# Four PSUM banks in one circle, score maxima as threads of their own, x loaded first, two rounds unrolled

### What does this kernel compute?

```python
def attention(q, k, v, mask):                       # layers sa (self) and ca (cross)
    scores = jnp.einsum('bhqd,bhkd->bhqk', q, k) / jnp.sqrt(jnp.float32(HD))
    scores = scores * mask - 10000.0 * (1.0 - mask)
    probs = jax.nn.softmax(scores, axis=-1)
    return jnp.einsum('bhqk,bhkd->bhqd', probs, v)
# la: x = keys and queries over [x, context] with a key mask; ga: scores + additive mask, grouped heads
# between the layers: layer norms, residual sums, two MLPs of 1024 hidden features
def step(s, rkvw):                                  # last block, over 256 steps, 32 heads of 8
    r_t, k_t, v_t, w_t = rkvw
    a = k_t[..., :, None] * v_t[..., None, :]
    out = jnp.einsum('bhi,bhij->bhj', r_t, u * a + s)
    s = a + w_t[..., :, None] * s
    return (s, out)
```

### Which lines change?

Five things are changed together; the arithmetic on the data is the same.

1. `psA` and `psL` (two banks each) become `psS`, four banks used in a circle, in the order in which PE comes to `A` tiles and `psL` tiles alike. A tile waits for the use four back.
2. The maxima steps of a layer (`A`, `m`, `M`, `F`) leave the stream's list and form a second thread of the stream. A thread may run ahead of the main one as far as its data allow.
3. Each engine gets its own order of the four threads (`a` to `d`: stream 0 main, stream 0 maxima, stream 1 main, stream 1 maxima), a long list of turns for both rounds.
4. The hardware loops go: both rounds are unrolled, waits compare with constants, nothing waits at the round's end, and `x` of the next round is loaded at step `r12`, once its buffer is free.
5. At the start, `x` of both sequences is loaded ahead of the other inputs, `w_qkv` is loaded at once, and the other early weights and constants wait until `x` has landed or later; the preparation of the shared mask moves behind the first projections. Later weights are loaded once their last reader's tile is complete.

`PARTS` is 1 for all layers, so a layer is not cut in parts. The strings of turns are left out below.

```diff
-MAXIMA = [[f"A{a}.{i}" for i in range(TILES[a])] + [f"m{a}", f"M{a}", f"F{a}"] for a in range(4)]
-STEPS = [*PROJECT[0], *MAXIMA[0], *PROBS[0], *FINISH[0],
...
-TURNS = (
-    3, 2, 2, 1, 1, 1, 1, 3, 1, 1, 1, 1, 17, 1, 1, 1, 2, 1, 1, 2, 1, 1, 3, 2, 1, 1, 1, 1, 1, 1, 1, 2, 1, 1, 3, 2, 2,
...
+MAIN = [*PROJECT[0], *PROBS[0], *FINISH[0],
...
+MAXIMA = [step for a in range(4) for step in maxima_steps(a)]
+THREADS = [(s, kind) for s in range(STREAMS) for kind in ("main", "maxima")]
...
+def schedule(turns):
+
+    lists = {"main": MAIN, "maxima": MAXIMA}
+    steps = [[(s, it, name) for it in range(ROUNDS) for name in lists[kind]] for s, kind in THREADS]
+    order, at = [], [0] * len(THREADS)
+    for turn in turns.split():
+        t, n = "abcd".index(turn[0]), int(turn[1:])
+        order += steps[t][at[t]:at[t] + n]
+        at[t] += n
...
+ORDER = {e: schedule(TURNS[e]) for e in ENGINES}
...
+def bank_use(step):
+    return [("max",) + at for at in max_tile(step)] + [("lin", n) for n in LIN_STEPS.get(step, "").split()[::2]]
+
+
+BANKS = 4
+USE = numbered("PE", bank_use)
...
-        psA = [ctx.enter_context(nc.psum_tensor(f"psA{i}", [P, 512], F32)) for i in range(2)]
+        psS = [ctx.enter_context(nc.psum_tensor(f"psS{i}", [P, 512], F32)) for i in range(BANKS)]
...
-        psL = [ctx.enter_context(nc.psum_tensor(f"psL{i}", [P, 512], F32)) for i in range(2)]
...
+        def bank_before(*use):
+
+            k = USE[use]
+            return [USE_AT[k - BANKS]] if k >= BANKS else []
...
+            load_x(0, batches[0])
             sp.dma_start(ident[:, :], arg["ident"]).then_inc(w_first.sem, 16)
+            load_x(0, batches[1])
             sp.dma_start(pvec[:, :], arg["pvec"]).then_inc(w_first.sem, 16)
...
+                if it + 1 < ROUNDS:
+                    yield "r12"
+                    sp.wait_ge(lin_dve.sem, LIN_OUT[z.s, it, "wo"])
+                    load_x(it + 1, z)
...
-            with sp.Fori(0, B // STREAMS) as it:
-                sp.wait_ge(dve_iter.sem, dve_iter.at(it, 1))
-                in_order(batch, it)
+            in_order("SP", batch, maxima)
...
-            pool.wait_ge(w_first.sem, 2 * 16)
-            load(0, 0)
-            for n in KEEP:
-                pool.dma_start(W[n], arg["W_" + n].rearrange("(c p) m -> p c m", p=P)).then_inc(w_keep.sem, 16)
...
+            load_first("w_qkv")
+            pool.wait_ge(batches[1].x_in.sem, 16)
+            for n in PLACES[0][0][1:]:
+                load_first(n)
...
+            def replace(it, place, use, last_read):
+
+                pool.wait_ge(lin_full.sem, max(LIN_N[s, it, last_read] for s in range(STREAMS)) + 1)
+                load(place, use)
...
+                released(bank_before(z.s, it, "lin", n) + ([(z.s, it, "lin", after)] if after else []))
+                return bank(z.s, it, "lin", n)
...
+                        released(bank_before(z.s, it, "max", a, p, i))
+                        t = bank(z.s, it, "max", a, p, i)
...
-            with pe.Fori(0, B // STREAMS) as it:
-                pe.wait_ge(dve_iter.sem, dve_iter.at(it, 1))
-                pe.wait_ge(act_iter.sem, act_iter.at(it, 1))
-                in_order(batch, it)
+            in_order("PE", batch, maxima)
...
             act.wait_ge(w_first.sem, 2 * 16)
-            act.wait_ge(w_smask.sem, 2 * 16)
...
-            with dve.Fori(0, B // STREAMS) as it:
-                links[0] = 0
-                in_order(batch, it)
-                for z in batches:
-                    dve.wait_ge(z.out_st.sem, z.out_st.at(it, 1))
...
+            in_order("DVE", batch, maxima)
```

More of the change, by code:

```diff
@@ L79, with maxima_steps @@
     + ["r12", "r13", "r14", "r15"]
-STEPS = [*PROJECT[0], *MAXIMA[0], *PROBS[0], *FINISH[0],
-         *PROJECT[1], *MAXIMA[1], *PROBS[1], *FINISH[1], *HIDDEN[1],
-         *PROJECT[2], *MAXIMA[2], *PROBS[2], *FINISH[2], *HIDDEN[2],
-         *PROJECT[3], *MAXIMA[3], *PROBS[3], *FINISH[3], *SHIFT]
-TURNS = (
[10 rows of a table removed]
[L100 to L111, removed]
+MAIN = [*PROJECT[0], *PROBS[0], *FINISH[0],
+        *PROJECT[1], *PROBS[1], *FINISH[1], *HIDDEN[1],
+        *PROJECT[2], *PROBS[2], *FINISH[2], *HIDDEN[2],
+        *PROJECT[3], *PROBS[3], *FINISH[3], *SHIFT]
+AHEAD = 2
+def maxima_steps(a):
+    steps = []
+    for p in range(PARTS[a]):
+        tiles = [f"A{a}.{p}.{i}" for i in range(TILES[a])]
+        if p:
+            tiles[AHEAD:AHEAD] = [f"M{a}.{p - 1}", f"F{a}.{p - 1}"]
+        steps += tiles + [f"m{a}.{p}"]
+    return steps + [f"M{a}.{PARTS[a] - 1}", f"F{a}.{PARTS[a] - 1}"]
+MAXIMA = [step for a in range(4) for step in maxima_steps(a)]
+THREADS = [(s, kind) for s in range(STREAMS) for kind in ("main", "maxima")]
+ROUNDS = B // STREAMS
+ENGINES = ("PE", "ACT", "DVE", "POOL", "SP")
+TURNS = {
[14 rows of a table added]
+    "ACT": (
[14 rows of a table added]
+    "DVE": (
[13 rows of a table added]
+    "POOL": (
[24 rows of a table added]
+}
+def schedule(turns):
[6 more added lines that the diff above has]
+        at[t] += n
+    assert at == [len(x) for x in steps]
     return order
-ORDER = schedule()
+ORDER = {e: schedule(TURNS[e]) for e in ENGINES}
 PV = (("ln1_s", 2), ("ln1_b", 2), ("sbq", 2), ("sbk", 2), ("ln2_s", 2), ("ln2_b", 2), ("cbq", 2),
@@ L157, with lin_tiles @@
 }
[L158 to L161, removed]
+LIN_STEPS.update({f"M{a}.{p}": f"{att[0]}_m{p} d" for a, att in enumerate(ATT) for p in range(PARTS[a])})
+def lin_tiles(engine):
+    return [(s, it, n, by) for s, it, step in ORDER[engine]
+            for n, by in zip(*[iter(LIN_STEPS.get(step, "").split())] * 2)]
@@ new lines, with numbered, position @@
+LIN = lin_tiles("PE")
+LIN_N = {tile[:3]: i for i, tile in enumerate(LIN)}
+LIN_BY = {n: by for *_, n, by in LIN}
+LIN_OUT = {tile[:3]: i + 1 for e, by in (("ACT", "a"), ("DVE", "d"))
+           for i, tile in enumerate(t for t in lin_tiles(e) if t[3] == by)}
+def numbered(engine, events):
+    return {e: i for i, e in enumerate((s, it) + e for s, it, step in ORDER[engine] for e in events(step))}
+def position(step, kind):
+    return tuple(int(x) for x in step[1:].split(".")) if step[0] == kind and step.count(".") == (kind != "e") + 1 else None
@@ new lines, in max_tile, with raw_tile, raw_mul, exp_tile @@
+def max_tile(step):
+    at = position(step, "A")
+    return [at] if at else []
+def raw_tile(step):
+    at = position(step, "B")
+    return [at] if at and at[2] < TILES[at[0]] else []
+def raw_mul(step):
+    return [at for at in raw_tile(step) if LAG[at[0]]]
+def exp_tile(step):
+    at = position(step, "B")
+    return [at[:2] + (at[2] - LAG[at[0]],)] if at and at[2] >= LAG[at[0]] else []
+def new_run(step):
+    return [at[:2] + (at[2] // 4,) for at in exp_tile(step) if at[2] % 4 == 0]
+def pv_product(step):
+    if position(step, "e"):
+        return [position(step, "e") + (TILES[position(step, "e")[0]] // 4 - 1,)]
+    return [at[:2] + (at[2] // 4 - 1,) for at in exp_tile(step) if at[2] % 4 == 1 and at[2] >= 4]
@@ new lines, in runs_per_group, with new_group, copied_group @@
+def runs_per_group(a):
+    return ATT[a][4] // P // 2
+def new_group(step):
+    return [at[:2] + (at[2] // runs_per_group(at[0]),) for at in pv_product(step) if at[2] % runs_per_group(at[0]) == 0]
+def copied_group(step):
+    if position(step, "e"):
+        return [position(step, "e") + (HEADS[position(step, "e")[0]] // 4 - 1,)]
+    return [at[:2] + (at[2] // (4 * runs_per_group(at[0])) - 1,) for at in exp_tile(step)
+            if at[2] % (4 * runs_per_group(at[0])) == 3 and at[2] >= 4 * runs_per_group(at[0])]
@@ L162 @@
+GROUP, GROUP_DONE = numbered("PE", new_group), numbered("ACT", copied_group)
+B_AT, RUN_AT, GROUP_AT = ([*x] for x in (B_TILE, RUN, GROUP))
 LNS = 7
-DVE_LINKS = 185
-ACT_LINKS = 2
 RES = ("ao", "co", "mo", "lo", "no", "go")
@@ L299, in value_columns, with in_order, rounds @@
             return self.vau[:, o:o + 32]
[L301 to L308, removed]
+    def in_order(engine, main, maxima=None):
+        def rounds(program, z):
+            for it in range(ROUNDS):
+                for name in program(it, z):
+                    yield it, name
+        programs = {"main": main, "maxima": maxima}
+        steps = {(s, kind): rounds(programs[kind], batches[s]) for s, kind in THREADS if programs[kind]}
+        at = {thread: next(x) for thread, x in steps.items()}
+        for s, it, name in ORDER[engine]:
+            thread = (s, "maxima" if name[0] in "AmMF" else "main")
+            if at.get(thread) == (it, name):
+                at[thread] = next(steps[thread], None)
+        assert not any(at.values()), at
     with ctx:
@@ L355, in row, with bank, pt_tile, b_tile @@
             return rvec[:, RV_AT[name][0]:RV_AT[name][0] + RV_AT[name][1]]
-        def pt_tile(run, t):
-            o = (run % 2) * 2048 + t * 512
-            return pt[:, o:o + 512]
+        def bank(*use):
+            return psS[USE[use] % BANKS]
+        def bank_before(*use):
+            k = USE[use]
```

(158 more changed lines are left out.)

427 lines of the change are left out of this document (185 added, 242 removed), and 82 rows, old and new, of tables (LIN_STEPS, TURNS).

### Where does the old version spend its time?

One profiled execution on the slowest core, in us unless ns is written; L12 is line 12 of the kernel. 1 busy time (PEld: TensorE's weight loads), 2 busy tenths in 40 slices (PEclk: granted clock), 3 DMA queues, 4 the chain that ended last, 5 costly groups with the idle time before them and its releaser, 6 DMA issues.

```text
span 1310.0 us, 18631 instructions
## 1 busy us (share of the span) xinstructions
PE 982.9 (75%) x5552; PEld 602.0 (46%) x5552; DVE 858.1 (66%) x2452; ACT 438.6 (33%) x826; POOL 92.2 (7%) x117
## 2 busy tenths in 40 slices
PE   2596787878897687886655877788788886888866
PEld 2244444652466233665542444456325552336644
DVE  4878877357514867687649787763774257677884
ACT  1033136311661286310220332263126522852102
POOL 3001100110001100000010011001100020000000
PEclk9698898985998689997875988989769985869978
DMA  7604130383012400000045053104800223000000
GB/s 251 142 1 135 47 65 1 95 203 50 18 34 68 117 1 2 2 1 0 4 115 109 2 137 81 29 1 133 198 17 18 51 95 73 3 1 2 1 0 17
DMA packets 45764, 75.95 MB, mean 58 GB/s; under 512 B 5872, under 2 KB 36720, under 8 KB 43032
## 3 DMA queue, kind: packets, MB, share of 16 engines
q1 hardware_dynamic: 38624, 48.86, 17.2%
q0 software_dynamic: 6464, 23.73, 5.4%
q10 hardware_dynamic: 576, 2.13, 0.4%
HBM read 60.25 MB, written 14.25 MB: 57 GB/s over the span
## 4 chain that ended last, share of the span: by engine, by line
PE 41%; DVE 27%; issue 14%; DMA 10%; ACT 6%; SPq 1%; DVEq 1%; POOL 1%; ACTq 0%; POOLq 0%
PE psL L604 7%; PE psO L720 6%; PE psA L658 6%; DVE psA L1265 4%; PE psB L686 4%; PE psL L767 3%; DVE rmax L1265 3%; PE psL L611 3%; DVE stk L1471 3%; PE psB L700 3%; DVE psB L1299 3%; DMA stk<-scr_k0la 2%; PE psL L632 2%; PE psL L883 2%; DMA res<-in_x 2%
## 5 line engine op out<-in xcount | busy, mean ns | idle before, releaser
L1265 DVE CUSTOM_DVE_ANT_0 psA<-psA,pm 128x256 f32<-128x256 f32 (+1 forms) x512 | 239.3, 516 | 89.3 <-PE psA L658 82.4
L989 ACT ACTIVATE pt<-psB 128x512 f32<-128x512 f32 x320 | 186.8, 599 | 300.0 <-PE psB L704 203.8
L658 PE MATMUL psA<-stk 96*128 96x256 bf16 (+1 forms) x640 | 183.8, 373 | 107.0 <-DVE rmax L1265 71.0
L686 PE MATMUL psB<-stk 98*128 98x256 bf16 (+1 forms) x768 | 153.6, 302 | 23.4 <-DVE psB L1312 9.9
L658 PEld LDWEIGHTS psA<-stk 96*128 96x128 bf16 x640 | 56.9, 108 | 214.0 <-DVE rmax L1265 168.4
L604 PE MATMUL psL<-actT,place 128*128 128x256 f32 x448 | 127.1, 440 | 18.8 <-ACT actT L955 7.9
L720 PE MATMUL psO<-pt,pm 128*32 128x256 f32 x1536 | 116.6, 426 | 12.2 <-ACT oh L1007 8.0
L604 PEld LDWEIGHTS psL<-actT,place 128*128 128x128 f32 x448 | 97.0, 224 | 43.1 <-issue 18.4
L686 PEld LDWEIGHTS psB<-stk 98*128 98x128 bf16 (+1 forms) x768 | 69.1, 105 | 94.7 <-DVE psB L1312 23.0
L522 POOL TENSOR_TENSOR rstd<-veps,mhalf 128x2 f32<-128x2 f32 x28 | 19.7, 702 | 1022.5 <-DVE veps L1206 808.9
L1265 DVE DVE_READ_ACCUMULATOR2_ANT rmax<- 128x1 f32 x640 | 90.4, 141 | 0.0
(11 more groups left out here) (183 smaller groups left out, 1419.0 us busy)
## 6 DMA issues: line engine op xcount, KB each, us to landing
scr_q<-stk SPq DMA_DIRECT2D x16, 384.0 KB, 3.2
stk<-scr_q SPq DMA_DIRECT2D x16, 384.0 KB
stk<-scr_q SPq DMA_DIRECT2D x16, 256.0 KB
place<-in_W_w POOLq DMA_DIRECT2D x4, 1024.0 KB, 6.6
place<-in_W_m POOLq DMA_DIRECT2D x4, 1024.0 KB, 6.6
place<-in_W_w_qkv POOLq DMA_DIRECT2D x3, 768.0 KB, 4.6
stk<-scr_q SPq DMA_DIRECT2D x16, 128.0 KB
place<-in_W_w_kv POOLq DMA_DIRECT2D x3, 512.0 KB, 5.8
```

The costliest lines, as they stand in the source:

```text
L658: mm = pe.matmul(psA[n % 2][:, j * keys:j * keys + keys], qs[0:rows, h0 + j, qc * P:qc * P + P], ks[0:rows, (h0 + j) // per, :], start=Tru ...
L686: mm = pe.matmul(t[:, j * S:j * S + S], ks[0:full_rows, hh // per, c * P:c * P + P], qs[0:full_rows, hh, :], start=(j == 0 and mode != "ad ...
L989: act.activation(pt_tile(r, i % 4), psB[n % 3][:, :], ACT.Exp, bias=bias).then_inc(p_full.sem, 1)
L1265: ins = dve.tensor_tensor_reduce(t, t, madd, 1.0, NEG, ALU.add, ALU.max, z.rmax[:, qc * 32 + h0 + j:qc * 32 + h0 + j + 1])
```

### How long did it take before?

| | value |
|---|---|
| runs | 1314.37 us median (1307.45 to 1315.19) |
| profiled execution | 1311.8 us, span 1310.0 us |
| mean granted PE clock | 0.853 |
| PE busy | 982.9 us (75% of the span) |
| PE weight loads, beside the matmuls | 602.0 us (46%) |
| DVE busy | 858.1 us (66%) |
| ACT busy | 438.6 us (33%) |
| POOL busy | 92.2 us (7%) |
| instructions in the trace | 18631 |

### What happened to the run time?

Slower: a run takes 1.0% more time than it did.

The changed kernel took 1325.07 us (median of 6 runs, 1321.1 to 1330.1) against 1311.99 us before (6 runs); the ratio is 1.010, 95% interval 1.0078 to 1.0122. It is slower by one per cent. 1204 us were forecast.

The account below looks back on a forecast made before the run. No single engine was taken to bound the kernel: PE and DVE wait for each other in turn, plus single chains. Start 12 + boundary 28 + body 70 = 110 us, so 1314 - 110 = 1204 us, in 8 of 10 cases 1145 to 1265.

Parts of the forecast that it names:

- the change can only fill idle time: Whole kernel: PE work is unchanged and no instruction of the costly groups goes away, so only idle time can be filled.
- the 35 us in each round: Both rounds' body: four banks, maxima running ahead, an order for each engine and constant waits recover about 35 us each.
- The start: Kernel start: x loaded first lands some 12 us earlier and mask preparation leaves the way to first projections; 12 us gained.
- The round boundary: Between rounds: early x and no barrier let stream 0 start while stream 1 finishes; 28 us gained.
- The 38 us: Round boundary: 38.3 us from the last output's store to round two's first score tile, one chain with PE half idle.
- The body: Both rounds' body: PE idles 124 us of 570; about 35 us recovered in each round, 70 us together.
- The strongest way to the other side: Body: circle couples projections to maxima, ill-fitting fixed orders make engines wait; 30 us lost each round, 1330 us; slower: 0.04.

### Why was the prediction wrong?

The main cause of the outcome is the new order of work on the engines. With everything else of the change kept and only the old order put back, the kernel took 1267.6 us; with the new orders it took 1325.1 us: they cost 57.5 us and turned a gain of 47 us into a loss of 13.

How they cost it: at the end of a layer the changed orders do two things. They put stream 0's last steps (output projection, norm, next queries and keys) behind nearly all of stream 1's `B` tiles (the second pass over the scores); before, these steps were spread among them. And they put stream 0's next maxima (the first pass over the scores of its next layer) behind stream 1's whole end of the layer; before, these maxima ran during it. Here is the changed kernel's chain of waits (start us, us, what) from where stream 1's last `B` tiles end:

```profile
126.37 0.43 PE psB L914 x2
126.79 2.07 PE psS L809 x8
128.88 0.70 DVE res L1418
...
142.74 0.69 DVE res L1418
...
156.43 7.93 DMA scr_q<-stk
...
165.66 6.01 DMA scr_k1ca<-stk
```

The residual sum of stream 0 stands at 128.88 and that of stream 1 at 142.74, 14 us apart where they had been 42, and behind them both streams pass through norm, projection, splitting and the bounce through DRAM together, with no score tiles of the other to fill PE and DVE. Stream 0's next maxima start at 160.8 us, 18 us behind stream 1's sum; with the old order they start at 132.4, 10 us ahead of it (142.9). Between 130 and 160 us PE was busy 17.8 of 30 us in the changed kernel and 22.0 with the old order. With the old order everywhere, but the steps at the ends of the first two layers in the changed sequence (both the held steps and the late maxima), the kernel took 1307.7 us against 1267.6: 40 us. With the old order in just the first two layers and the hidden layer, the changed kernel took 1282.1 us, 43 us less. Moving only the held steps back among stream 1's tiles and leaving the maxima late did not help: 1346.4 us, 21 us more, with stream 0's maxima still 17 us behind stream 1's sum (168.5 and 151.7). The page on Perfetto Trace Analysis of the Trainium skill (section Optimization Strategy) has the rule behind it: where a kernel has regimes with different limits, performance may improve by interleaving them. This case's traces agree: where one stream's maxima start 10 us ahead of the other's residual sum the kernel took 1267.6 us, where they start 18 us behind it 1325.1. The distance between the two streams' sums alone does not order the times: 42, 14 and 33 us go with 1267.6, 1325.1 and 1346.4.

A second effect rides on the first. The mean granted clock is 0.866 with the old order, 0.825 with the new ones and 0.833 with the old order but the changed sequence at the ends of the first two layers, and PE is busy 994.3 instead of 955.6 us with the same 5552 matmuls, as more of them run at the lower of the two levels, 1.2 GHz: 1302 of them start there instead of 904, in 465 instead of 341 us at that level. Busy time of the changed kernel in steps of 10 us, behind the two residual sums (stretch, length, then busy us and instructions of PE, PEld, DVE, ACT, POOL, the granted clock, DMA share, GB/s):

```profile
140.00:150.00 10.00, 3.44 (x14) 2.41 (x15) 6.17 (x13) 1.44 (x3) 5.04 (x7) 0.89 0.76 192
150.00:160.00 10.00, 7.40 (x24) 5.77 (x22) 5.19 (x12) 1.68 (x4) 5.16 (x8) 0.77 1.03 248
160.00:170.00 10.00, 7.74 (x30) 2.15 (x30) 9.20 (x49) 0.00 (x0) 0.00 (x0) 0.57 0.82 207
```

PE first is busy 3.4 of 10 us, then the clock falls to 0.57, and the maxima that start at 160.8 us meet a slow PE. Maxima run at a low clock before the change, too (0.50 from 45 to 60 us), so these rows alone do not show which brought which. The Trainium skill (TensorE: Matmul & The Clock Gate, Part 1) says that the gate drops an idle TensorE to half its rate; these rows agree as far as they go, while no run here held the clock fixed, so how much of the 57.5 us is clock and how much is waiting was not separated.

Point by point, as the prediction put it:

- That no work of PE is changed and so "the change can only fill idle time": this is the step that failed, and with it the 35 us in each round that four banks, maxima ahead, new orders and constant waits were to recover together. The matmuls stayed, but the order that filled the idle time of before was replaced, and an order can open idle time and lower the clock as well as close it. The sum had a term for what five new orders would recover and none for what the old one was already giving.
- The start, 12 us from an x that lands 12 us earlier and from mask preparation out of the way: nothing in the changed kernel. Stream 1's x landed 16.5 us earlier, but stream 0's had landed at 7.5 us already, and its projections wait for weights until 20.3 us before and 21.7 after. The mask preparation left the time in which DVE waited for x (5.7 to 10.9 us) for 30.7 to 35.4 us, still ahead of the first maximum. The first maximum starts at 49.4 us against 49.7.
- The round boundary, 28 us from an early x and no wait at the round's end: with the barrier and the late x put back, at the old order, the kernel took 1265.6 us against 1267.6 without, so at that order the barrier was worth nothing. The 38 us that I took for a gap to close are the head of round two, a chain of norm, projections and bounce through DRAM. In the changed kernel the output store stands in it still (8.15 us), as the next norm writes the buffer that is being stored. From stream 1's last sum to the first maximum of round two it was 54.0 us before, 43.1 us in the changed kernel and, with the old order, 47.9 us without the barrier (51.7 with it).
- The body, 70 us: four banks were right in kind, and at the old order they gave half of it. Splitting them two and two again cost 34.5 us, and PE's wait for the maxima is 29.9 us with the circle against 72.9 us without. Unrolling with constant waits, early x and no barrier gave 12 us together (1302.1 against 1314.1). The new orders, with the maxima ahead, took 57.5 us where they were to give.
- The strongest way to the other side named two causes: that the circle couples projections and maxima, and that fixed orders do not fit. The first did not happen at the old order, where the circle gained 34.5 us; with the new orders the banks were not split, but there the trace has PE's projections waiting for a maximum under 1 us in all, and its score tiles for a projection's reader at most 7 us. The second is nearer to what happened, though it was the place of the steps in the orders and not their durations. Its time, 1330 us, is 5 us from the measured one, in part by luck, as it counted the circle as a loss. I gave it 4 chances in 100. It deserved far more: the position of stream 0's steps behind stream 1's tiles stands in the lists of turns and could have been held against the trace of before.

What stays open: why merely spreading stream 0's end of the layer among stream 1's tiles, in the changed orders, made the kernel slower still (1346.4 us). The traces show stream 1's end of the layer pushed back by 11 us and stream 0's next maxima standing behind it, but no run set those maxima free alone, so how much is due to them and how much to the held steps is open. Of the 14.5 us that the changed orders cost in the later layers, no run shows the cause, nor whether the maxima as a thread of their own are a gain under a better placement.

### What carries over to other kernels?

When a change brings banks, buffers and a new order together, ask what the old order was hiding: find in the trace which step of one stream fills the serial stretch of the other, and whether it still stands there after the change. Lay step names over the trace and compare when one stream ends a layer and when the other's next score tiles start: here, at the end of the first layer, they started 10 us ahead of it in the three kernels with four banks in a circle that took 1265.6 to 1282.1 us, and 17 to 19 us behind it in the three that took 1307.7 to 1346.4. An offset between the streams that shrinks (42 to 14 us here) is a hint, but 33 us of offset went with the slowest kernel of all. Joining two pairs of banks to one circle paid 34.5 us of 1300 on its own, and undoing one part at a time is what shows it.

### What did the runs show that I had not expected?

- The circle gave 34.5 us even at an order that had been laid for two pairs of banks, near the 43 us by which PE's wait for the maxima fell.
- The barrier at the round's end and the late load of x cost nothing measurable: 1265.6 us with them, 1267.6 without.
- Freeing the held steps without the maxima behind them gave 19 us of the 28 us of lost offset back and made the kernel 21 us slower (1346.4 against 1325.1).
- The clock differs by 0.04 between kernels with the same matmuls (0.866 against 0.825), with PE's busy time 39 us apart; and it did not follow PE's busy share, which is 75 or 76% in both.
